# A graph-network kernel: a unit list of 220 places in place of 244, and edge lines packed in pairs

## The chip, the cores and the metric

The kernel runs on one core of a Trainium2 chip. The metric is the device time of one execution in microseconds; shown is the median of three runs. A profile is one further execution, recorded instruction by instruction.

## The reference

The input is 6250 nodes with 256 features each and 200000 edges (src, dst), sorted by dst. Three parts follow each other, each added to its input:

```
xn = layernorm(x)
h = xn @ W;  norm = dinv[src] * dinv[dst]
gnn = relu(segment_sum(h[src] * norm, dst) + b)
mix = linear attention, a GELU layer and two layer norms over xn
x = x + gnn + mix
x = x + ffn(layernorm(x))
```

The feed-forward part routes each node to one of 8 experts, with a capacity, and runs two float32 layers.

## The kernel before

A first block, `prepare` (L201), loads x, works out degrees and the table of scaled rows h in DRAM (`node_table`, L361: a high and a low half of 256 values each in float16, 1 KB a row), and the lists that the second block, `edges_to_output` (L909), goes by. The second block sums over the edges and computes the mix part in one stage, and the routing and the experts after it.

The edges are cut into 1563 chunks of 128. Half of them goes one way, half another, and the chip finds out from the data which half goes which way (`first_ok`, L519).

The **items** are pairs of a chunk and a pair of destination nodes, 19 tiles of 128. Each tile takes its edges' source and destination numbers by two indirect gathers of 512 B rows (`edges_of`, L1298), VectorE makes codes of them (`code`, L2061), and the stage's 608 steps build from these an adjacency of sources and items: one-hot tiles on VectorE (L2057), four matmuls (L1409), a cast on ScalarE (L1835), and then a dense product with the table held on chip (L1419).

The **units** are four chunks each, 196 in a half. A list of `NGI` places (L39) pairs a unit with a block of 128 destination nodes; since the edges are sorted, unit and block number together make the place. `unit_keys` and `unit_places` (L529, L549) work out which unit and which block a place has; the lines of a place's unit, 512 sources and 512 destinations, come by four gathers ahead of the stage (L1351), are coded (`line_codes`, L2137) and turned into `unit_src` and `unit_code`. For each place GpSimd then gathers 4 x 128 rows of the table into a ring of four buffers (`rows_of_unit`, L1308), VectorE builds a selection (L2121), ScalarE scales it (L2008), TensorE sums by eight matmuls (`unit`, L1563) into `p_nd`, and VectorE adds that to the block's sums (L2133).

All engines follow one list of steps written out by hand: step s builds one part of a tile, and the units and the parts of the mix are spread evenly over the steps. The units are at

```python
UNITS_FROM, UNITS_TO = 16, NV * SPV + 6        # 16 and 614
UNITS_FROM + i * (UNITS_TO - UNITS_FROM) // (NGI - 1)
```

GpSimd's program at a step issues the gathers of the place four further on, after a wait for the sum that frees the ring buffer. It also holds the two additions and products of the mix (L1320, L1326) and, every second tile, the gathers of edges. Steps up to some 115 hold the mix's sums of keys and values, the others its remaining parts. SP's queue carries the loads of `prepare`, the table stores behind a wait, and then the x rows of the mix.

Of the kernel before, what the change touches and what calls it, by code (L numbers as in the profile page):

```python
# [7 lines left out]
ALU = mybir.AluOpType  # L8
# [29 lines left out]
WIN2 = NUNIT - NWIN  # L38
NGI = NWIN + NBLK - 1  # L39
RING = 4  # L40
# [12 lines left out]
UNIT_EXP = 11  # L53
assert NGRP <= NBLK and SKIP <= NGD and NGI <= 2 * P and 2 * (NWIN // 2) == NWIN and NWIN // 2 <= P
assert SKIP * P <= NITEM - NGD * P + P - 1 and NGRP * P >= NITEM and (2 * SKIP + 1) == NGRP
H, DH = 8, C // 8
# [51 lines left out]
def build(nc, x, srcR, dstR, dstF, gW, gb, WqkvT, ln1g, ln1b, W1T, b1, W2T, b2, ln2g, ln2b, gateW, gateb,  # L108
          w1, fb1, w2, fb2, out):
    feats = nc.dram_tensor("node_features", (NPAD, ROW), F32, kind="Internal").ap()  # L110
    table = nc.dram_tensor("node_table", (NPAD, 2 * C), F16, kind="Internal").ap()
    mixed = nc.dram_tensor("mixed_rows", (NPAD, C), F32, kind="Internal").ap()

    with ExitStack() as top:
# [71 lines left out]
        dma_w = sem("dma_w")  # L186
        dma_table = sem("dma_table")

        prepare(nc, sb, ps, sem, locals())
# [11 lines left out]
def prepare(nc, sb, ps, sem, g):  # L201

    (x, dstR, dstF, table, acc, res, halves, item_chunk, item_dst, place_in, item_block, ncol, rstd, nmr, dinv, headmask,
     ident, col, eps_ln, wq_sb, w1t_sb, w2t_sb, dma_w, consts, v1, sqd) = (g[k] for k in (
        "x", "dstR", "dstF", "table", "acc", "res", "halves", "item_chunk", "item_dst", "place_in", "item_block", "ncol",
        "rstd", "nmr", "dinv", "headmask", "ident", "col", "eps_ln", "wq_sb", "w1t_sb", "w2t_sb", "dma_w",
# [16 lines left out]
    with ExitStack() as st:  # L223
# [28 lines left out]
        unit_row_f = sb("unit_row_f", [P, 2], st=st)  # L252
        first_ok = sb("first_ok", [P, 1], st=st)
        hist = sb("hist", [P, NGRP], st=st)
        totals = sb("totals", [NGRP, P], st=st)
# [76 lines left out]
        def _(sp):  # L332
# [21 lines left out]
            with nc.allow_non_contiguous_dma("small per-feature columns"):  # L354
                for k in ("b1", "ln1g", "ln1b"):
                    sp.dma_start(g["cols"][k][:], g[k].rearrange("(k p) -> p k", p=P)).then_inc(dma_w, 16)

            for gi in range(ND):
                lo, hi = known(gi)
                sp.wait_ge(low_ok, hi)  # L360
                sp.dma_start(table[lo * P:hi * P, :].rearrange("(b p) c -> p b c", p=P), halves[:, lo:hi, :]  # L361
                             ).then_inc(g["dma_table"], 16)
# [66 lines left out]
        def _(v):  # L429
# [99 lines left out]
            def unit_keys():  # L529
# [8 lines left out]
                link(V.tensor_scalar(head_key_i[:], head_key_i[:], 7, None, ALU.arith_shift_right))  # L538
                link(V.tensor_copy(head_key[:], head_key_i[:]))
                for t in range(2):  # L540
                    link(V.scalar_tensor_tensor(head_key[:, t:t + 1], head_key[:, t:t + 1], float(t * nw),
                                                node_n[0:nw, 0:1], ALU.add, ALU.add))
# [6 lines left out]
            def unit_places():  # L549

                v.wait_ge(head_ps, 1)
                link(V.tensor_copy(unit_f[:], p_blk[:, 404:406]))
                link(V.tensor_tensor(unit_blk[:], node_n[:, 0:2], unit_f[:], ALU.subtract))
                v.sem_inc(head_sb, 1)
# [354 lines left out]
def edges_to_output(nc, sb, ps, sem, g):  # L909

    (srcR, dstR, x, table, mixed, dma_table, unit_block, unit_row, unit_base, unit_sign, unit_from, acc, res, node16, item_chunk, item_dst, place_in, item_block, ncol, sqd, rstd, nmr, kvz, ident, col,
     wq_sb, w1t_sb, w2t_sb, dma_w, v1, headmask) = (g[k] for k in (
        "srcR", "dstR", "x", "table", "mixed", "dma_table", "unit_block", "unit_row", "unit_base", "unit_sign",
        "unit_from", "acc", "res", "halves", "item_chunk", "item_dst", "place_in", "item_block", "ncol", "sqd", "rstd",
# [29 lines left out]
    with ExitStack() as st:  # L944
# [19 lines left out]
        kr = yn  # L964
        src_e, dst_e = early.take("src_e", [P, P], I32), early.take("dst_e", [P, P], I32)
        high_e = early.take("high_e", [P, P], I32)
        wrong_e = early.take("wrong_e", [P, P])
        lines = Space(nc, g["res_at"], g["nodes_end"])
        line_src, line_dst = (lines.take(n, [P, 2, GU * P], I32) for n in ("line_src", "line_dst"))
        line_f, line_code = (lines.take(n, [P, 2, GU * P]) for n in ("line_f", "line_code"))  # L970
# [322 lines left out]
        def _(pool):  # L1293
# [4 lines left out]
            def edges_of(q):  # L1298

                wait(pool, coded_rows, q)  # L1300
                nc.gpsimd.indirect_dma_start(src_e[:], None, srcR,
                                             bass.IndirectOffsetOnAxis(item_chunk[:, q:q + 1], 0)
                                             ).then_inc(edge_rows, 16)
                nc.gpsimd.indirect_dma_start(dst_e[:], None, dstR,
                                             bass.IndirectOffsetOnAxis(item_chunk[:, q:q + 1], 0)
                                             ).then_inc(edge_rows, 16)
# [22 lines left out]
            def step(s):  # L1329
# [7 lines left out]
                for q in halves_at(s):  # L1337
# [4 lines left out]
                    if k == 0 and 0 <= c - 1 < NBLK:  # L1342
# [3 lines left out]
            nc.gpsimd.tensor_tensor(g["bias_b"]["b2"][:], g["bias_b"]["b2"][:], x1r[:, 1, :], ALU.add  # L1346
                                    ).then_inc(bias_sum, 1)
            edges_of(0)
            for h in range(2):
                for line, rows_l in ((line_src, srcR), (line_dst, dstR)):  # L1350
                    nc.gpsimd.indirect_dma_start(line[:, h, :], None,  # L1351
                                                 rows_l[0:NT * P].rearrange("(u c) e -> u (c e)", c=GU),
                                                 bass.IndirectOffsetOnAxis(unit_row[:, h:h + 1], 0)
                                                 ).then_inc(line_in, 16)
            edges_of(1)
# [684 lines left out]
        def _(v):  # L2040
# [20 lines left out]
            def code(q):  # L2061

                v.wait_ge(edge_rows, 32 * (q + 1))
                wait(v, turned_codes, q)
# [72 lines left out]
            def line_codes(h):  # L2137

                V.tensor_copy(line_f[:, h, :], line_src[:, h, :]).then_inc(line_ok, 1)
                v.wait_ge(line_ok, 2 * h + 1)  # L2140
                chain(V.tensor_scalar(line_src[:, h, :], line_dst[:, h, :], 1, None, ALU.arith_shift_right))
                chained()
                for c in range(GU):
                    chain(V.tensor_scalar(line_code[:, h, c * P:(c + 1) * P], line_src[:, h, c * P:(c + 1) * P],
                                          unit_sign[:, 0:1], unit_from[:, h, c:c + 1], ALU.mult, ALU.add))
                chained()
                chain(V.tensor_scalar(line_code[:, h, :], line_code[:, h, :], 0.0, float(P * P), ALU.is_lt, ALU.mult))
                chained()
                V.scalar_tensor_tensor(line_code[:, h, :], line_dst[:, h, :], unit_base[:, h:h + 1],
                                       line_code[:, h, :], ALU.subtract, ALU.add).then_inc(line_ok, 1)  # L2150

# [459 lines left out]
            for s in range(ONER - 1):  # L2611
                one_hots(s)
            v.wait_ge(line_in, 16 * 4)
            for h in range(2):
# [82 lines left out]
```

## Time and profile before

| | us |
|---|---|
| median of three runs | 2144.84 (2141.27 to 2151.53) |
| the profiled execution | 2149.81 |
| its span, first to last instruction | 2148.1 |
| TensorE busy in it | 1794.9 |
| VectorE busy | 1543.1 |
| GpSimd busy | 1290.5 |
| ScalarE busy | 1065.4 |

The busy times are shares of an average over different stages: the lists are made until some 121 us, the edge stage runs from 152 to 1640 us, routing until 1760 us, and the experts until the end. In the views L with a number is the line of the kernel, PE is TensorE, DVE VectorE, ACT ScalarE and POOL GpSimd. A wait is put down to the engine and line that released it; "issue" is a time in which the engine waited for nothing that the profile shows. A gather's row on POOL is its issuing alone; its landing stands with the DMA issues.

### The profile page before, as it was taken

How to read it: one execution, taken by the hardware profiler on the slowest of the kernel's cores; microseconds unless marked ns; L12 is line 12 of the kernel's file. 1: busy time of each engine (PE TensorE's matmuls, PEld its weight loads, DVE VectorE, ACT ScalarE, POOL GpSimd, SP SyncE). 2: the span in 40 equal slices, each digit the busy share in tenths (PEclk: the TensorE clock that was granted, in tenths of full speed). 3: DMA queues.
4: the chain of work that ended last, by engine and by line, in shares of the span. 5: the costliest groups of instructions: out<-in, count | busy, mean ns of one | idle time of the engine just before them, and what ended most of it. 6: DMA issues, size and time to landing. Idle time of an engine off the chain costs nothing.

```text
span 2148.1 us, 36489 instructions
## 1 busy us (share of the span) xinstructions
PE 1794.9 (84%) x11523; PEld 1381.8 (64%) x11523; DVE 1543.1 (72%) x4743; ACT 1065.4 (50%) x2345; POOL 1290.5 (60%) x1340
## 2 busy tenths in 40 slices
PE   7728888889888888887788888888887759999997
PEld 6515555556665666565566666666655749998997
DVE  7854444447787878777788778888864858877886
ACT  2425444545554555555455545545532556555553
POOL 7325455657777777777777777777771022433341
PEclk9759999999999999999999999999997569999999
DMA  6243333323333333333333333333337432232220
GB/s 200 67 133 93 89 89 89 101 87 99 106 106 108 104 106 104 108 105 100 109 101 107 105 103 107 107 108 106 101 109 255 138 106 64 84 97 69 78 80 8
DMA packets 132442, 222.03 MB, mean 103 GB/s; under 512 B 33747, under 2 KB 93742, under 8 KB 132132
## 3 DMA queue, kind: packets, MB, share of 16 engines
q0 software_dynamic: 56352, 148.09, 24.3%
q1 hardware_dynamic: 61412, 61.18, 8.9%
q10 hardware_dynamic: 14496, 10.53, 1.5%
q8 instruction: 91, 1.49, 0.3%
q14 instruction: 91, 0.75, 0.1%
HBM read 188.71 MB, written 33.77 MB: 104 GB/s over the span
## 4 chain that ended last, share of the span: by engine, by line
PE 38%; POOL 32%; issue 12%; DVE 7%; ACT 2%; DMA 2%; DVEq 0%; ACTq 0%; POOLq 0%; SPq 0%
POOL ring L1312 28%; PE p_m L1419 5%; PE p_q L1498 4%; PE p_y L1693 4%; PE p_s L1693 4%; PE p_b L1679 3%; PE p_b L1409 3%; PE p_nd L1572 2%; PE p_nd L1574 2%; PE p_q L1604 2%; PE p_m L1679 2%; PE p_nd L1679 2%; POOL x1r L1320 2%; PE p_y L1503 2%; POOL x1r L1326 1%
## 5 line engine op out<-in xcount | busy, mean ns | idle before, releaser
L1312 POOL DMA_INDIRECT ring<-node_table,unit_src x976 | 957.8, 981 | 397.0 <-issue 285.1
L1835 ACT CAST adj<-p_b 128x392 f16<-128x392 f32 x608 | 294.4, 484 | 575.1 <-PE p_b L1409 573.9
L2057 DVE TENSOR_TENSOR one_src<-iota,codes 128x512 bf16<-128x512 bf16 x608 | 274.6, 452 | 354.2 <-PE p_b L1409 350.5
L1419 PE MATMUL p_m<-node_halves,adj 128*128 128x512 f16 x1862 | 504.8, 389 | 3.0 <-DVE rows_v L2084 2.2
L1572 PE MATMUL p_nd<-ring,unit_sel 128*128 128x256 f16 x976 | 236.3, 281 | 100.5 <-DMA ring<-node_table,unit_src 48.6
L1409 PE MATMUL p_b<-one_edge,one_src 128*128 128x98 bf16 x2432 | 316.1, 267 | 2.7 <-ACT adj L1835 1.2
L1409 PEld LDWEIGHTS p_b<-one_edge,one_src 128*128 128x128 bf16 x2432 | 239.3, 116 | 78.2 <-issue 11.3
L1419 PEld LDWEIGHTS p_m<-node_halves,adj 128*128 128x128 f16 x1862 | 186.3, 104 | 131.5 <-issue 25.7
L1574 PE MATMUL p_nd<-ring,unit_sel 128*128 128x256 f16 x976 | 236.9, 281 | 0.0
L2057 DVE TENSOR_TENSOR one_edge<-iota,codes 128x392 bf16<-128x392 bf16 x608 | 234.2, 385 | 0.0
L1572 PEld LDWEIGHTS p_nd<-ring,unit_sel 128*128 128x128 f16 x976 | 112.2, 115 | 160.9 <-issue 103.7
L1386 POOL DMA_INDIRECT out_dram<-oo,slot_node x64 | 74.7, 1167 | 223.7 <-DVE oo L2525 196.5
L2008 ACT ACTIVATE unit_sel<-unit_sel 128x512 f16<-128x512 f16 x244 | 154.3, 632 | 12.9 <-DVE unit_sel L2121 12.7
L1368 POOL DMA_INDIRECT rows<-node_features,slot_row x64 | 72.2, 1128 | 140.1 <-DVE slot_node L2646 121.1
L1574 PEld LDWEIGHTS p_nd<-ring,unit_sel 128*128 128x128 f16 x976 | 112.6, 115 | 15.9 <-issue 2.0
L2133 DVE TENSOR_TENSOR acc<-acc,p_nd 128x256 f32 x244 | 101.3, 415 | 20.9 <-PE p_nd L1574 10.8
L2121 DVE TENSOR_TENSOR unit_sel<-iota,unit_code 128x512 f16<-128x512 bf16 x244 | 106.2, 435 | 0.0
L1498 PE MATMUL p_q<-wq_sb,xnT_m 128*128 128x512 f32 x196 | 100.1, 636 | 0.5 <-ACT xnT_m L1735 0.5
L1455 PE MATMUL p_t<-xnT_m,wq_sb 128*128 128x128 f32 x392 | 59.2, 298 | 32.5 <-ACT x1T L1764 31.9
L1693 PE MATMUL p_s<-w2h,hTh 128*128 128x256 f32 x256 | 75.6, 295 | 3.0 <-DVE hTl L2533 2.9
L1455 PEld LDWEIGHTS p_t<-xnT_m,wq_sb 128*128 128x128 f32 x392 | 51.5, 205 | 40.1 <-issue 40.1
L2533 DVE TENSOR_TENSOR hTl<-hbuf,hTh 128x978 fp32r<-128x978 f32 x64 | 75.4, 1178 | 2.2
(385 smaller groups left out, 3924.9 us busy)
## 6 DMA issues: line engine op xcount, KB each, us to landing
ring<-node_table,unit_src POOLq DMA_INDIRECT x976
xin<-in_x SPq DMA_DIRECT2D x98, 128.0 KB, 2.8
w1raw<-in_w SPq DMA_DIRECT2D x8, 1024.0 KB, 5.3
w2raw<-in_w SPq DMA_DIRECT2D x8, 1024.0 KB, 6.7
res<-in_x SPq DMA_DIRECT2D x7, 896.0 KB, 10.5
mixed_rows<-rows_out_m SPq DMA_DIRECT2D x49, 128.0 KB, 2.4
res<-mixed_rows SPq DMA_DIRECT2D x7, 896.0 KB, 11.0
node_features<-res ACTq DMA_DIRECT2D x20, 256.0 KB, 2.6
```

Source lines behind the costliest of these rows:

```text
L1312: nc.gpsimd.indirect_dma_start(ring[:, i % RING, c, :], None, table, bass.IndirectOffsetOnAxis(unit_src[:, i, c:c + 1], 0)).then_inc(lande ...
L1409: mm = pe.matmul(p_b[n % 2][:, u * HI2:(u + 1) * HI2], one_src[:, n % ONER, :, u], one_edge[:, n % ONER, :, u], start=True, stop=True)
L1419: mm = pe.matmul(p_m[:], adj[:, k % 2, h, :], node16[:, h, :], start=(h == 0), stop=(h == NBLK - 1))
L1455: pe.matmul(p_qr[:, m, :], wq_sb[:, a, m * P:(m + 1) * P], xnT[:, a, :], start=(a == 0), stop=(a == CH - 1))
L1498: pe.matmul(p_kv, xnT[:, a, :], wq_sb[:, a, C:3 * C], start=(a == 0), stop=(a == CH - 1))
L1572: pe.matmul(p_g[:, 0:C], unit_sel[:, i % 2, 1, :, c], ring[:, i % RING, c, 0:C], start=(c == 0), stop=False)
L1574: mm = pe.matmul(p_g[:, 0:C], unit_sel[:, i % 2, 0, :, c], ring[:, i % RING, c, C:2 * C], start=False, stop=(c == GU - 1))
L1679: mm = pe.matmul(e_f[c % 4][:, 0:NH[h]], w[:, a, j * P:(j + 1) * P], b[:, a, h * NH[0]:h * NH[0] + NH[h]], start=(q == 0), stop=(q == len( ...
L1693: mm = pe.matmul(e_y[t % 2][:, 0:C], h[:, j, t * P:(t + 1) * P], w[:, j, :], start=(q == 0), stop=(q == len(parts) - 1))
L1835: nc.scalar.copy(adj[:, n // SPV % 2, :, n % SPV * 2 * IB:(n % SPV + 1) * 2 * IB] .rearrange("p h (u r) -> p h u r", r=2), p_b[n % 2][:, 0 ...
L2008: nc.scalar.activation(unit_sel[:, i % 2, 1], unit_sel[:, i % 2, 0], ACT.Copy, scale=float(1 << UNIT_EXP)).then_inc(unit_scaled, 1)
L2057: V.tensor_tensor(tile[:, n % ONER], iota4[:, 0:m, :], codes[:, q % 2, a, at:at + IB].rearrange("p (m u) -> p m u", m=1) .broadcast_to([P, ...
```

## The change

The list of places begins at place 24 where the second half of the chunks goes by units (`first_ok` is 1), so that it holds 196 + 49 - 1 - 24 = 220 places. `unit_keys` takes the shift off the keys, `unit_places` adds it to the block number; everything else runs over the smaller `NGI`. And SP copies the source and destination lines into one DRAM tensor in which a chunk's two lines stand side by side: an edge tile then takes one gather of 1 KB rows in place of two of 512 B, and a half of the places' lines one gather of 4 KB rows in place of two of 2 KB. GpSimd waits for the copies (`dma_both`) before the first of these gathers.

```diff
...
 WIN2 = NUNIT - NWIN
-NGI = NWIN + NBLK - 1
+UFROM = 24
+NGI = NWIN + NBLK - 1 - UFROM
 RING = 4
...
 assert NGRP <= NBLK and SKIP <= NGD and NGI <= 2 * P and 2 * (NWIN // 2) == NWIN and NWIN // 2 <= P
+assert min((c // GU - WIN2) + (NGD * P - c) // (P // 2) for c in range((NCHUNK + 1) // 2, NCHUNK + 1)) >= UFROM
+assert max(c // GU + (SKIP * P - 1 - c) // (P // 2) for c in range((NCHUNK - 1) // 2 + 1)) < NGI
+assert (NCHUNK + 1) // 2 >= GU * WIN2 and (NCHUNK - 1) // 2 < GU * NWIN
 assert SKIP * P <= NITEM - NGD * P + P - 1 and NGRP * P >= NITEM and (2 * SKIP + 1) == NGRP
...
     table = nc.dram_tensor("node_table", (NPAD, 2 * C), F16, kind="Internal").ap()
+    edge_rows_d = nc.dram_tensor("edge_rows", (NT * P + 1, 2, P), I32, kind="Internal").ap()
     mixed = nc.dram_tensor("mixed_rows", (NPAD, C), F32, kind="Internal").ap()
...
         first_ok = sb("first_ok", [P, 1], st=st)
+        unit_shift = sb("unit_shift", [P, 1], st=st)
         hist = sb("hist", [P, NGRP], st=st)
...
 
+            for i, rows_l in enumerate((srcR, dstR)):
+                sp.dma_start(edge_rows_d[0:NT * P, i, :], rows_l[0:NT * P]).then_inc(g["dma_both"], 16)
+                sp.dma_start(edge_rows_d[NT * P:NT * P + 1, i, :], rows_l[NT * P:NT * P + 1]).then_inc(g["dma_both"], 16)
             for gi in range(ND):
...
                 link(V.tensor_copy(head_key[:], head_key_i[:]))
+                link(V.tensor_scalar(unit_shift[:], first_ok[:], float(UFROM), None, ALU.mult))
+                link(V.tensor_scalar(head_key[:], head_key[:], unit_shift[0:nw, 0:1], None, ALU.subtract))
                 for t in range(2):
...
                 link(V.tensor_copy(unit_f[:], p_blk[:, 404:406]))
-                link(V.tensor_tensor(unit_blk[:], node_n[:, 0:2], unit_f[:], ALU.subtract))
+                link(V.scalar_tensor_tensor(unit_blk[:], node_n[:, 0:2], unit_shift[:, 0:1], unit_f[:], ALU.add,
+                                            ALU.subtract))
                 v.sem_inc(head_sb, 1)
...
         kr = yn
-        src_e, dst_e = early.take("src_e", [P, P], I32), early.take("dst_e", [P, P], I32)
+        edge_e = early.take("edge_e", [P, 2, P], I32)
+        src_e, dst_e = edge_e[:, 0, :], edge_e[:, 1, :]
         high_e = early.take("high_e", [P, P], I32)
...
         lines = Space(nc, g["res_at"], g["nodes_end"])
-        line_src, line_dst = (lines.take(n, [P, 2, GU * P], I32) for n in ("line_src", "line_dst"))
+        line_e = lines.take("line_e", [P, 2, GU, 2, P], I32)
         line_f, line_code = (lines.take(n, [P, 2, GU * P]) for n in ("line_f", "line_code"))
...
                 wait(pool, coded_rows, q)
-                nc.gpsimd.indirect_dma_start(src_e[:], None, srcR,
-                                             bass.IndirectOffsetOnAxis(item_chunk[:, q:q + 1], 0)
-                                             ).then_inc(edge_rows, 16)
-                nc.gpsimd.indirect_dma_start(dst_e[:], None, dstR,
+                nc.gpsimd.indirect_dma_start(edge_e[:].rearrange("p a e -> p (a e)"), None,
+                                             edge_rows_d.rearrange("r a e -> r (a e)"),
                                              bass.IndirectOffsetOnAxis(item_chunk[:, q:q + 1], 0)
...
                                     ).then_inc(bias_sum, 1)
+            pool.wait_ge(dma_both, 16 * 4)
             edges_of(0)
             for h in range(2):
-                for line, rows_l in ((line_src, srcR), (line_dst, dstR)):
-                    nc.gpsimd.indirect_dma_start(line[:, h, :], None,
-                                                 rows_l[0:NT * P].rearrange("(u c) e -> u (c e)", c=GU),
-                                                 bass.IndirectOffsetOnAxis(unit_row[:, h:h + 1], 0)
-                                                 ).then_inc(line_in, 16)
+                nc.gpsimd.indirect_dma_start(line_e[:, h].rearrange("p c a e -> p (c a e)"), None,
+                                             edge_rows_d[0:NT * P].rearrange("(u c) a e -> u (c a e)", c=GU),
+                                             bass.IndirectOffsetOnAxis(unit_row[:, h:h + 1], 0)
+                                             ).then_inc(line_in, 16)
             edges_of(1)
...
 
-                v.wait_ge(edge_rows, 32 * (q + 1))
+                v.wait_ge(edge_rows, 16 * (q + 1))
                 wait(v, turned_codes, q)
...
 
-                V.tensor_copy(line_f[:, h, :], line_src[:, h, :]).then_inc(line_ok, 1)
+                by_chunk = line_f[:, h, :].rearrange("p (c e) -> p c e", c=GU)
+                dst_by_chunk = line_code[:, h, :].rearrange("p (c e) -> p c e", c=GU)
+                line_src, line_dst = line_e[:, h, :, 0, :], line_e[:, h, :, 1, :]
+                V.tensor_copy(by_chunk, line_src).then_inc(line_ok, 1)
                 v.wait_ge(line_ok, 2 * h + 1)
-                chain(V.tensor_scalar(line_src[:, h, :], line_dst[:, h, :], 1, None, ALU.arith_shift_right))
+                chain(V.tensor_scalar(line_src, line_dst, 1, None, ALU.arith_shift_right))
                 chained()
                 for c in range(GU):
-                    chain(V.tensor_scalar(line_code[:, h, c * P:(c + 1) * P], line_src[:, h, c * P:(c + 1) * P],
+                    chain(V.tensor_scalar(line_code[:, h, c * P:(c + 1) * P], line_e[:, h, c, 0, :],
                                           unit_sign[:, 0:1], unit_from[:, h, c:c + 1], ALU.mult, ALU.add))
...
                 chained()
-                V.scalar_tensor_tensor(line_code[:, h, :], line_dst[:, h, :], unit_base[:, h:h + 1],
-                                       line_code[:, h, :], ALU.subtract, ALU.add).then_inc(line_ok, 1)
+                V.scalar_tensor_tensor(dst_by_chunk, line_dst, unit_base[:, h:h + 1],
+                                       dst_by_chunk, ALU.subtract, ALU.add).then_inc(line_ok, 1)
 
...
                 one_hots(s)
-            v.wait_ge(line_in, 16 * 4)
+            v.wait_ge(line_in, 16 * 2)
             for h in range(2):
...
                 line_turned(2 * h)
```

## Rows read from the trace of the kernel before

**Rows 1.** Stages: length, busy us (instructions) of PE, PEld, DVE, ACT, POOL, granted clock, DMA.

```profile
152.00:480.00 328.00, 285.45 (x1592) 181.99 (x1593) 142.40 (x428) 155.68 (x409) 176.98 (x182) 0.97 0.32 92
480.00:1640.00 1160.00, 973.74 (x6703) 718.70 (x6702) 906.32 (x2997) 594.41 (x1283) 897.38 (x926) 0.96 0.37 107
520.00:680.00 160.00, 132.99 (x952) 99.57 (x953) 128.90 (x433) 86.82 (x185) 125.64 (x131) 1.00 0.36 105
700.00:1600.00 900.00, 758.46 (x5223) 562.66 (x5220) 721.23 (x2385) 470.96 (x1020) 708.16 (x730) 0.96 0.36 105
```

**Rows 2.** Chain of waits that ended last, 480 to 1640 us, shares by line.

```profile
by line: POOL ring L1312 51.2%; issue 18.1%; PE p_m L1419 5.3%; POOL x1r L1320 2.8%; POOL x1r L1326 2.7%; PE p_b L1409 2.3%; PE p_nd L1572 1.9%; PE p_nd L1574 1.7%; DMA ring<-node_table,unit_src 1.3%; PE p_t L1455 1.2%; POOL src_e L1301 1.0
```

**Rows 3.** GpSimd instructions, 480 to 1640 us: count, busy, mean ns, idle before.

```profile
L1312 POOL DMA_INDIRECT ring<-node_table,unit_src x800 | 786.7, 983 | 238.7 <-issue 228.1 <-PE p_nd L1574 7.8
...
L1304 POOL DMA_INDIRECT dst_e<-in_dstR,item_chunk x14 | 13.7, 978 | 4.3 <-issue 4.3
```

**Rows 4.** What GpSimd waited for, 480 to 1640 us: us, times, longest.

```profile
POOL ring L1312 <- issue: 228.1, 769, 0.3
POOL ring L1312 <- PE p_nd L1574: 7.8, 12, 4.8
```

**Rows 5.** What TensorE waited for, 480 to 1640 us: us, times, longest.

```profile
PE p_nd L1572 <- DMA ring<-node_table,unit_src: 48.6, 36, 3.2
PE p_t L1455 <- ACT x1T L1764: 31.9, 32, 2.2
...
PE p_nd L1572 <- issue: 16.7, 16, 2.2
```

**Rows 6.** Stages, the instructions of L1409 alone: TensorE matmuls, weight loads.

```profile
480.00:1640.00 1160.00, 256.55 (x1976) 194.41 (x1975) 0.96 0.37 107
520.00:680.00 160.00, 35.90 (x276) 26.96 (x276) 1.00 0.36 105
700.00:1600.00 900.00, 200.51 (x1544) 152.33 (x1544) 0.96 0.36 105
```

**Rows 7.** TensorE in order of time, one unit: start us, us.

```profile
1004.67 0.27 PE L1572 MATMUL p_nd<-ring,unit_sel 128*128 128x256 f16 x1
...
1005.55 0.52 PE L1409 MATMUL p_b<-one_edge,one_src 128*128 128x98 bf16 x4
```

**Rows 8.** GpSimd in order of time, first and last gather of the start.

```profile
128.59 0.99 POOL L1301 DMA_INDIRECT src_e<-in_srcR,item_chunk  x1
...
134.94 0.95 POOL L1351 DMA_INDIRECT line_dst<-in_dstR,unit_row  x1 [0.30 <-issue]
```

**Rows 9.** VectorE in order of time: key cast, first use of crow, first of the lines.

```profile
50.04 0.30 DVE L539 CAST head_key<-head_key_i 98x2 f32<-98x2 int32 x1
...
60.90 1.23 DVE L614 TENSOR_TENSOR less<-crow,node_n 128x1024 bf16<-128x1024 int32 x1
...
138.67 0.43 DVE L2139 CAST line_f<-line_src 128x512 f32<-128x512 int32 x1 [2.23 <-DMA line_dst<-in_dstR,unit_row]
```

**Rows 10.** DMA issues: median us from issue to landing.

```profile
src_e<-in_srcR,item_chunk POOLq DMA_INDIRECT x19, 2.6
...
line_src<-in_srcR,unit_row POOLq DMA_INDIRECT x2, 3.5
```

**Rows 11.** SP queue in order of time: last parameter load, first table store.

```profile
28.57 0.71 SPq L356 DMA_DIRECT2D col_ln1b<-in_ln1b  x1
83.64 0.37 SPq L361 DMA_DIRECT2D node_table<-node_halves  x1
```

**Rows 12.** DMA queue of software gathers: packets, MB, share of 16 engines.

```profile
q0 software_dynamic: 56352, 148.09, 24.3%
```

**Rows 13.** Ring gathers by stage: length, GpSimd busy us (instructions).

```profile
152.00:480.00 328.00, 171.12 (x176) 0.97 0.32 92
480.00:1640.00 1160.00, 786.72 (x800) 0.96 0.37 107
```

**Rows 14.** Ring gathers, 480 to 1640 us: ns min/median/max, first and last start.

```profile
L1312 POOL DMA_INDIRECT ring<-node_table,unit_src x800: 942/946/1737, 480.4 to 1622.3; - x160
```

More of the change, by code:

```diff
@@ L187, in build @@
         dma_table = sem("dma_table")
+        dma_both = sem("dma_both")
         prepare(nc, sb, ps, sem, locals())
@@ L201, in prepare @@
 def prepare(nc, sb, ps, sem, g):
-    (x, dstR, dstF, table, acc, res, halves, item_chunk, item_dst, place_in, item_block, ncol, rstd, nmr, dinv, headmask,
+    (x, srcR, dstR, dstF, table, edge_rows_d, acc, res, halves, item_chunk, item_dst, place_in, item_block, ncol, rstd, nmr, dinv, headmask,
      ident, col, eps_ln, wq_sb, w1t_sb, w2t_sb, dma_w, consts, v1, sqd) = (g[k] for k in (
-        "x", "dstR", "dstF", "table", "acc", "res", "halves", "item_chunk", "item_dst", "place_in", "item_block", "ncol",
+        "x", "srcR", "dstR", "dstF", "table", "edge_rows_d", "acc", "res", "halves", "item_chunk", "item_dst", "place_in", "item_block", "ncol",
         "rstd", "nmr", "dinv", "headmask", "ident", "col", "eps_ln", "wq_sb", "w1t_sb", "w2t_sb", "dma_w",
@@ L909, in edges_to_output @@
 def edges_to_output(nc, sb, ps, sem, g):
-    (srcR, dstR, x, table, mixed, dma_table, unit_block, unit_row, unit_base, unit_sign, unit_from, acc, res, node16, item_chunk, item_dst, place_in, item_block, ncol, sqd, rstd, nmr, kvz, ident, col,
+    (edge_rows_d, x, table, mixed, dma_table, dma_both, unit_block, unit_row, unit_base, unit_sign, unit_from, acc, res, node16, item_chunk, item_dst, place_in, item_block, ncol, sqd, rstd, nmr, kvz, ident, col,
      wq_sb, w1t_sb, w2t_sb, dma_w, v1, headmask) = (g[k] for k in (
-        "srcR", "dstR", "x", "table", "mixed", "dma_table", "unit_block", "unit_row", "unit_base", "unit_sign",
+        "edge_rows_d", "x", "table", "mixed", "dma_table", "dma_both", "unit_block", "unit_row", "unit_base", "unit_sign",
         "unit_from", "acc", "res", "halves", "item_chunk", "item_dst", "place_in", "item_block", "ncol", "sqd", "rstd",
```

## The prediction

> **What bounds the kernel now.** I read the stages first, then in the longest one who waits for whom.
>
> The busy time by stage [rows 1] shows two kinds of pace. From 152 to 480 us TensorE is busy 285.45 of 328 us (0.87) and GpSimd 177. From 480 to 1640 us TensorE is busy 973.74 of 1160 us (0.84), GpSimd 897.38: more than half of the run, and no engine looks full. The chain of waits over that stage [rows 2] says which one is: 51.2% is GpSimd's gather into the ring, and the 18.1% called issue is mostly the gap ahead of those gathers. The gaps come from the other views: in this stretch 800 gathers take 786.7 us, 983 ns each [rows 3], and GpSimd lost 228.1 us to issue ahead of 769 of them, at most 0.3 us each, but only 7.8 us to TensorE [rows 4]. It is never idle for want of a free ring place, so a gather costs (786.7 + 228.1) / 800 = 1.268 us, and a unit of four 5.07 us.
>
> TensorE's own waits [rows 5] show what this does to it: 48.6 us for a landing ring gather and 16.7 us at the same instruction without a known releaser, 65.3 us in all. Its other waits, of which that for ACT's x1T (31.9 us) is the longest, add up to some 120 us (1160 - 973.7 - 65.3): they lie between engines and don't go with the ring. The step builds two tiles of one-hots and four matmuls of L1409, so 1976 of these [rows 6] are 494 steps, 2.35 us each.
>
> **The shorter list.** The units are spread over the same steps 16 to 614, 220 in place of 244. 24 units leave, and their gathers, selection, scaling, eight matmuls and addition with them. I take them as even: the 800 gathers of this stage [rows 3] are 200 units, and a tenth less is 180, so 20 go here and 4 in the stage before.
>
> - GpSimd: 20 x 5.07 = 101.5 us. Nothing else queued there takes their place.
> - TensorE: the eight matmuls begin 0.11 us apart, the next instruction 0.88 us after the first [rows 7]: 20 x 0.88 = 17.6 us, and 4 x 0.88 = 3.5 us from 152 to 480 us, where TensorE and what it waits for set the pace and GpSimd's relief is worth nothing.
> - VectorE and ScalarE lose two and one instructions a unit; both have idle time in the stage [rows 1], so I count nothing.
>
> **One gather for an edge list's two lines.** Steady state: 14 gathers less here, (13.7 + 4.3) / 14 = 1.29 us each [rows 3], 18.0 us of GpSimd. That the gather fetches rows of 1 KB in place of 512 B I cost at nothing on GpSimd, since it issues as many rows; the landing isn't waited for, as the rows are fetched two tiles ahead. GpSimd is freed of 101.5 + 18.0 = 119.5 us.
>
> Before the edge stage the change also shortens a start. The first edge gather was issued at 128.59 us and the last of four line gathers at 134.94 us [rows 8], and VectorE began on the lines at 138.67 us, as the last landed [rows 9]. Two gathers in front and two of four go: the last line gather starts 3 x 1.27 = 3.8 us earlier. It carries 512 KB: the 64 KB gather landed in 2.6 us and the 256 KB one in 3.5 [rows 10], so 256 KB more take 1.2 us if the slope holds; gain 2.6 us (bounds: 3.8 if size is free, 0.3 if the landing doubles). That VectorE reads source and destination with a stride I take as free (bounds: nothing, and the 0.43 us of the first cast once more for each of some ten instructions, 4 us). Two small VectorE instructions are added to the keys, and one takes a third operand: 2 x 0.3 us by the cast at 50.04 us [rows 9], 0.6 us, the bounds being nothing and that. Start: 2 us less, between 4 less and 4 more.
>
> **The packing.** Four DRAM-to-DRAM copies go onto SP's queue behind the parameter loads, which end at 29.28 us, and before the table stores, the first of which SP issues at 83.64 us [rows 11]. SP has nothing to issue in these 54 us, so issuing is covered; the stores queue behind the copies' data only if these take longer than that. GpSimd's new wait for them sits before its first edge gather at 128.59 us, 99 us after the issue; behind it stand all the edge, line and ring gathers, and behind those VectorE's codes and TensorE's first transposes. No row shows such a copy. It moves 3328 rows of 512 B, 208 for each of 16 DMA engines. The nearest packets are those of the software queue: 24.3% of 16 engines for 56352 packets [rows 12] is 148 ns each, so 31 us. Bounds: hidden (nothing), and a copy that ends after 128.59 us, below. The crow gathers, on GpSimd at that time, are first read at 60.90 us [rows 9]: I cost sharing the DMA engines with the copies at nothing, and a few us if that cover is gone.
>
> **What is late next, and the sum.** GpSimd's 119.5 us don't all reach the end: TensorE follows with 17.6 us less work, without the ring waits, and with its 120 us of other waits. Ends for the 65.3 us of ring waits: all gone, or 25 us of them, the rest coming back as waits for ACT and VectorE, which then have less slack. I take three quarters, 49 us. The granted clock adds something: 0.96 from 700 to 1600 us, so mostly at the 2.4 GHz level with some time at 1.2, but 1.00 from 520 to 680 us [rows 1]. TensorE's busy time is 758.46 us for 1544 / 4 = 386 steps in the one, 132.99 us for 69 in the other [rows 1, 6]: 1.965 against 1.927 us, over 494 steps 19 us. These rows don't tell whether less waiting keeps it up: I take the middle, 10 (ends 0 and 19).
>
> Stage: 17.6 + 49 + 10 = 77 us, ends 43 and 102. As a check, TensorE would then be busy (973.7 - 27.6) / 1083 = 0.87, its share from 152 to 480 us, where it isn't held by GpSimd, which has 119.5 - 77 = 42 us in hand. With 3.5 and 2 us: 82 us off the profiled 2149.81 us (0.2% over the median of the runs, 2144.84), or 2067; scaled to the median 2062 us. The same with the ends gives 2036 to 2102.
>
> **Rivals.**
> - GpSimd still sets the pace. For: it is never idle now [rows 4], and TensorE waits no more than 36 times for a gather [rows 5]. Against: the check above. The stage loses the 119.5 us, in all 127: 2018 us.
> - The ring waits come back in full as other waits. For: they are a third of TensorE's idle time only, and 120 us of others stand. Then 17.6 + 3.5 + 2 = 23 us go: 2122 us.
> - Gathers grow as VectorE gets denser. In the rows the mean goes from 171.12 / 176 = 0.972 to 786.72 / 800 = 0.983 us between the two stages, as VectorE's busy share goes from 0.43 to 0.78 [rows 1, 13]; in the second the median is 946 ns and the longest 1737 [rows 14]. By that slope a share of 0.83 adds 0.002 us. It decides from the gather at which GpSimd's saving is used up: 119.5 us over 720 remaining gathers, 0.17 us each. Then the time stays at 2145. The Trainium skill (SBUF — State Buffer, in its section on SBUF's two separate sides) has a rule for this: a DMA issued from GpSimd can't write its descriptors while a VectorE instruction holds the port pair that the two share, and waits for its end. By that rule a gather that meets one such instruction more waits for the rest of it, and 0.17 us each would undo the gain; the trace agrees in that some gathers are long, but its slope is small.
> - Slower: the copies land late. Place: GpSimd's wait before its first edge gather. Price: every us past 128.59, one for one, since nothing later in the kernel can begin without the codes. It decides against the gain at 99 + 82 = 181 us of copying, 0.87 us a row, six times the 148 ns; at twice that, 2145 + 181 = 2326 us. Between 99 and 181 us it only eats the gain.
> - The change doesn't do what it says: ring gathers stay at 976, or 24 places are gathered elsewhere. The count is fixed when the program is written, so little speaks for it; 2145 us.
>
> **How the numbers follow.** Forecast 0.70, GpSimd's pace 0.15, waits that come back 0.09, slower gathers 0.02, late copies 0.03, no shorter list 0.01. A difference of 0.5% (11 us) is what a measurement of this kernel can tell from none. The first three are faster by more: 0.94; same 0.03, slower 0.03. The range takes the forecast's ends, 2036 to 2102, and GpSimd's pace: 2018 to 2102 us, leaving out the waits that come back and the rest.
>
> **What would show it.** 880 ring gathers, 19 edge gathers and 2 line gathers in the changed profile; about 720 ring gathers between the same steps and the ring waits of TensorE down from 65 us to some 16; GpSimd waiting for TensorE's p_nd by tens of us where it now waits 7.8; TensorE's busy share of the stage near 0.87. Chain: ring gathers no longer half of it. Wrong would be a chain still made of gathers, a gather well over 1 us, a wait of GpSimd before its first edge gather near 128 us, or a stage that keeps more than 1117 us of its 1160.

## Result and profile after

The changed kernel takes 2077.02 us (2074.97 to 2077.23) against 2145.52 us, medians of four runs each: ratio 0.9677, 95% interval 0.9652 to 0.9701. That is 69 us where 83 were forecast, inside the range. Its profiled execution spans 2075.2 us, the one before 2148.1.

Where the 73 us of the two spans lie shows in three instants of TensorE: the first product with wq, the last of the key sums, and the run of 32 dense matmuls that closes the long stage. TensorE of the kernel after, in order of time:

```profile
147.93 3.78 PE L1510 MATMUL p_q<-wq_sb,xnT_m 128*128 128x512 f32 x4 [0.52 <-ACT xnT_m L1747]
...
468.19 0.71 PE L1515 MATMUL p_y<-v,kf 106*128 106x130 f32 x4 [2.16 <-DVE kf L2270]
...
1552.32 7.07 PE L1431 MATMUL p_m<-node_halves,adj 128*128 128x512 f16 x32
```

Before, they stood at 152.08, 476.59 and 1627.02. So the start gives 4.2 us (forecast 2), the next stage 4.3 (3.5), the long stage 66.3 (1150.4 to 1084.1; forecast 77), and the rest loses 1.8. The shortfall is in the long stage. Its rows, with the columns of [rows 1] and in both kernels cut at these instants, first after:

```profile
468.20:1552.30 1084.10, 938.85 (x6518) 694.53 (x6519) 878.41 (x2944) 584.98 (x1262) 814.02 (x832) 0.97 0.35 101
```

and before:

```profile
476.60:1627.00 1150.40, 968.50 (x6679) 716.67 (x6680) 901.80 (x2983) 594.03 (x1282) 897.38 (x926) 0.96 0.36 105
```

TensorE's busy time fell by 29.7 us (forecast 17.6 + 10), its idle time by 36.7, from 181.9 to 145.3 (forecast 49). What it waits for now, 468 to 1552 us, against [rows 5]:

```profile
PE p_nd L1584 <- issue: 37.3, 35, 3.0
PE p_t L1467 <- ACT x1T L1776: 30.9, 33, 1.4
PE p_y L1498 <- ACT gT L1783: 21.5, 16, 3.4
PE p_t L1482 <- ACT xnT_m L1804: 19.9, 25, 1.8
...
PE p_nd L1584 <- DMA ring<-node_table,unit_src: 4.7, 3, 2.3
```

The wait for a landing gather is nearly gone (48.6 to 4.7). The one at the same matmul that the profile can't name rose from 16.7 to 37.3, but in part this is a change of name: in the kernel before, 480 to 1640 us, the matmul also waited under the name of ScalarE's scaling of the selection, and now no wait bears that name:

```profile
PE p_nd L1572 <- ACT unit_sel L2008: 10.7, 8, 2.4
```

GpSimd now waits, against [rows 4]; the gathers themselves, against [rows 3], are the second of the next two fences:

```profile
POOL ring L1324 <- issue: 190.4, 643, 0.3
POOL ring L1324 <- PE p_nd L1586: 67.0, 60, 4.1
```

```profile
L1324 POOL DMA_INDIRECT ring<-node_table,unit_src x720 | 719.3, 999 | 259.9 <-issue 190.4 <-PE p_nd L1586 67.0
...
L1315 POOL DMA_INDIRECT edge_e<-edge_rows,item_chunk x14 | 13.6, 972 | 3.5 <-issue 3.4
```

720 gathers as forecast, and 67.0 us of waiting for ring space where 7.8 stood. The chain of waits over the stage has moved from GpSimd (51.2% in [rows 2]) to TensorE:

```profile
by line: PE p_m L1431 16.8%; issue 10.7%; PE p_b L1421 8.8%; POOL ring L1324 5.9%; PE p_nd L1584 5.6%; PE p_nd L1586 5.0%; DVE one_edge L2069 4.4%; DVE one_src L2069 3.3%; PE p_y L1498 3.2%; PE p_t L1467 2.5%; DVE unit_sel L2133 2.1%; PE p_
```

One of the waits without a name, all engines in order of time:

```profile
568.58 0.42 DVE L2133 TENSOR_TENSOR unit_sel<-iota,unit_code 128x512 f16<-128x512 bf16 x1
...
569.89 0.16 DVE L2240 SCALAR_TENSOR_TENSOR nm<-mv,r 128x2 f32<-128x2 f32 x1
...
570.09 0.60 ACT L1789 ACTIVATE yn<-yn,nm,r 128x256 f32<-128x256 f32 x1 [2.57 <-DVE nm L2240]
570.60 0.61 ACT L2020 ACTIVATE unit_sel<-unit_sel 128x512 f16<-128x512 f16 x1
...
571.31 0.28 PE L1584 MATMUL p_nd<-ring,unit_sel 128*128 128x256 f16 x1 [2.96 <-issue]
```

The unit's eight matmuls begin as ScalarE ends its scaling of the selection. That scaling stands in ScalarE's queue behind a normalisation, which waited 2.57 us for VectorE; VectorE in turn built the selection only at 568.58. All 35 unnamed waits of this stage end in the same way, 0.09 or 0.10 us after a scaling does, and so do the 16 unnamed and the 8 named ones of the kernel before, within 0.13 us. So TensorE waited 27.4 us for the scaling before (16.7 + 10.7) and waits 37.3 now.

Reading: the path selection, scaling, matmul is started too late. The experiments had to show whether that, and not GpSimd, is what remains.

### The profile page after: what moved, and what is told of

Its sections match the earlier page's. It is cut to its first block, busy times and chain, and to the rows that moved or that the text cites. A ratio compares the mean times of both kernels' runs of the same rounds, so it can differ in the third digit from the quotient of the medians.

```text
span 2075.2 us, 35839 instructions
## 1 busy us (share of the span) xinstructions
PE 1760.3 (85%) x11331; PEld 1357.3 (65%) x11331; DVE 1516.2 (73%) x4697; ACT 1055.0 (51%) x2321; POOL 1190.1 (57%) x1223
## 4 chain that ended last, share of the span: by engine, by line
PE 56%; DVE 18%; issue 8%; ACT 5%; POOL 4%; DMA 2%; DVEq 1%; ACTq 0%; SPq 0%; POOLq 0%
PE p_m L1431 11%; PE p_b L1421 6%; PE p_q L1510 4%; PE p_y L1705 4%; PE p_s L1705 4%; PE p_nd L1584 4%; PE p_nd L1586 3%; POOL ring L1324 3%; PE p_b L1691 3%; DVE one_edge L2069 3%; DVE one_src L2069 2%; PE p_q L1616 2%; PE p_y L1498 2%; PE p_m L1691 2%; PE p_y L1515 2%
## 5 line engine op out<-in xcount | busy, mean ns | idle before, releaser
L1324 POOL DMA_INDIRECT ring<-node_table,unit_src x880 | 876.6, 996 | 434.1 <-issue 245.5
L2069 DVE TENSOR_TENSOR one_src<-iota,codes 128x512 bf16<-128x512 bf16 x608 | 265.1, 436 | 313.1 <-PE p_b L1421 305.8
L1584 PE MATMUL p_nd<-ring,unit_sel 128*128 128x256 f16 x880 | 212.0, 280 | 59.8 <-issue 41.2
L2069 DVE TENSOR_TENSOR one_edge<-iota,codes 128x392 bf16<-128x392 bf16 x608 | 240.5, 396 | 0.0
L1586 PE MATMUL p_nd<-ring,unit_sel 128*128 128x256 f16 x880 | 211.6, 279 | 0.0
L1584 PEld LDWEIGHTS p_nd<-ring,unit_sel 128*128 128x128 f16 x880 | 101.1, 115 | 106.5 <-issue 66.7
L2020 ACT ACTIVATE unit_sel<-unit_sel 128x512 f16<-128x512 f16 x220 | 139.0, 632 | 24.4 <-DVE unit_sel L2133 23.5
L1586 PEld LDWEIGHTS p_nd<-ring,unit_sel 128*128 128x128 f16 x880 | 101.3, 115 | 16.5 <-issue 1.6
L2145 DVE TENSOR_TENSOR acc<-acc,p_nd 128x256 f32 x220 | 91.4, 415 | 17.0 <-PE p_nd L1586 8.0
L2133 DVE TENSOR_TENSOR unit_sel<-iota,unit_code 128x512 f16<-128x512 bf16 x220 | 97.4, 443 | 0.0
L1467 PE MATMUL p_t<-xnT_m,wq_sb 128*128 128x128 f32 x392 | 54.8, 283 | 31.2 <-ACT x1T L1776 30.9
L1498 PE MATMUL p_y<-w2t_sb,gT 128*128 128x256 f32 x196 | 60.6, 437 | 21.5 <-ACT gT L1783 21.5
```

Of the source, the lines that this page charges most:

```text
L1324: nc.gpsimd.indirect_dma_start(ring[:, i % RING, c, :], None, table, bass.IndirectOffsetOnAxis(unit_src[:, i, c:c + 1], 0)).then_inc(lande ...
L1498: pe.matmul(p_y[:, 0:C], gT[:, a, :], w2t_sb[:, a, :], start=(a == 0), stop=(a == CH - 1))
L1584: pe.matmul(p_g[:, 0:C], unit_sel[:, i % 2, 1, :, c], ring[:, i % RING, c, 0:C], start=(c == 0), stop=False)
L1586: mm = pe.matmul(p_g[:, 0:C], unit_sel[:, i % 2, 0, :, c], ring[:, i % RING, c, C:2 * C], start=False, stop=(c == GU - 1))
L2020: nc.scalar.activation(unit_sel[:, i % 2, 1], unit_sel[:, i % 2, 0], ACT.Copy, scale=float(1 << UNIT_EXP)).then_inc(unit_scaled, 1)
L2069: V.tensor_tensor(tile[:, n % ONER], iota4[:, 0:m, :], codes[:, q % 2, a, at:at + IB].rearrange("p (m u) -> p m u", m=1) .broadcast_to([P, ...
```

## Experiments

Every ratio is to the kernel before on the same chip; 0.001 is 2.1 us, and a difference of two ratios is known to about 0.004. In the first four, G says that GpSimd's gathers set the pace, W that TensorE with its waits for VectorE and ScalarE does.

**Parts of the change.** The list of 220 places alone, edge lists fetched as before:

> The changed kernel without the packing: 220 places, but two gathers for an edge tile and four for the lines, no copies. Two theories of the changed kernel (2077 us). W: with 220 places TensorE and its waits for ScalarE and VectorE set the pace of the edge stage, and GpSimd has time in hand. G: GpSimd still sets it. The packing takes 14 x 1.29 = 18 us off GpSimd in the stage and some 2.4 us off its start. W: that is worth little in the stage, so 2079 to 2086 us here. G: all 18 us come back, 2077 + 20 = 2097 us.

0.9662 (0.9639 to 0.9685), 2081.93 us: no different from the whole change, though GpSimd has 14 edge gathers more in the long stage, which lasts 1083.2 us (whole change 1084.1). That is W. The packing alone, with `UFROM = 0`:

> The changed kernel with the list at 244 places (shift of 0 in place of 24): the packing alone. Both theories hold that GpSimd sets the pace at 244 places, so its 18 us and the start's 2 us show in full: 2145 - 20 = 2125 us. A third, that the packing is worth only its start at either length, gives 2143 us, and late copies would give more than 2145 us.

0.9918 (0.9894 to 0.9941): 18 us off, and the long stage drops by 17.9 us, as much as the 18.0 that [rows 3] give for 14 gathers. The same 18 us of GpSimd count in full with 244 places, and with 220 nothing of them can be measured.

**Half the gathers.** Two row gathers in a unit instead of four; the other two chunks read the first two's rows again, so the sums are of the wrong rows.

```diff
-                for c in range(GU):
+                for c in range(GU // 2):
...
-                    pe.matmul(p_g[:, 0:C], unit_sel[:, i % 2, 1, :, c], ring[:, i % RING, c, 0:C], start=(c == 0),
+                    pe.matmul(p_g[:, 0:C], unit_sel[:, i % 2, 1, :, c], ring[:, i % RING, c % 2, 0:C], start=(c == 0),
...
```

The product with the rows' other half is changed in the same way, and TensorE waits for two landings in place of four.

On the kernel after, then on the kernel before:

> The changed kernel with two gathers a unit in place of four: the rows of the third and fourth chunk of a unit are not fetched, those of the first two are multiplied twice, so TensorE, VectorE and ScalarE do the same work and GpSimd half of its gathers (the output is not the reference's). GpSimd is then far from the bound. W: only the ring's real lateness goes, 4.7 us of named and some of the 37.3 us of unnamed waits: 2055 to 2075 us. G: the stage drops to what the other engines need, 2040 us or less.

> The kernel before with two gathers a unit in place of four, in the same way (third and fourth chunk's rows not fetched; the output is not the reference's): 244 places of work on every engine but GpSimd. It splits the change in two: what GpSimd's relief gave and what the smaller work of the others gave. Both theories: the time of the half-gather kernel with 220 places plus TensorE's work for 24 units (21 us) and the start (2 us), so 2080 to 2098 us, that is, GpSimd's relief gave two thirds of the gain or more. If GpSimd did not set the pace before: 2130 us or more.

0.9558 (0.9532 to 0.9583) and 0.9755 (0.9724 to 0.9786). Relief of GpSimd is worth 53 us with 244 places and 26 with 220: less, as W says, but more than W allowed. The stage with 220 places and half the gathers:

```profile
472.00:1534.50 1062.50, 928.90 (x6519) 691.94 (x6520) 869.45 (x2944) 583.06 (x1262) 453.88 (x472) 0.98 0.20 59
```

Against the kernel after, the same matmuls take 10.0 us less and TensorE's idle time is 11.7 shorter. Its unnamed wait is still 37.3 us: that wait isn't for gathers. In the three runs so far with 220 places the wait for the scaling, named or not, is 37.3, 40.3 and 37.3 us (whole change, list alone, half the gathers), in the three with 244 places it is 27.4, 24.9 and 28.8 (before, packing alone, half the gathers). So the selection was late at 244 places too, and the wait grew with the shorter list, not with GpSimd's relief; how the list lengthens it isn't shown.

**The selection's path.** Scaling placed earlier in ScalarE's own step:

```diff
+                for i in units_at(n + SEL_LEAD - 1):
+                    unit_high(i)
                 for q in halves_at(n):
...
-                for i in units_at(n + SEL_LEAD - 1):
-                    unit_high(i)
```

> The kernel after with one move on ScalarE: the unit's selection is scaled ahead of the step's query-key and mixing work, not behind it (VectorE has built it a step before). Theory S (what is left of TensorE's waits ahead of a unit, 37.3 us in 35 waits without a named releaser, is for this scaling, queued behind ScalarE work that itself waits for VectorE): most of the 37 us goes, 20 to 37 us off, ratio to the kernel before 0.950 to 0.959 (the kernel after stands at 0.968). Rival G (GpSimd's gathers still set the pace and would take the gap): the waits come back as ring waits, not over 5 us off, 0.966 to 0.970. Rival Q (the scaling, 0.61 us, now stands ahead of the adjacency cast or the normalisations that TensorE waits for): no gain or slower, 0.968 to 0.978, with p_m, p_t or p_y waits grown.

0.9664 (0.9636 to 0.9692): nothing. The ratio would fit G better than Q, but the waits are Q's. TensorE and ScalarE, 469 to 1552 us:

```profile
PE p_t L1467 <- ACT x1T L1776: 45.7, 34, 3.3
PE p_y L1498 <- ACT gT L1783: 30.7, 22, 4.4
PE p_t L1482 <- ACT xnT_m L1804: 27.1, 31, 2.4
...
PE p_nd L1584 <- issue: 9.0, 16, 1.5
...
ACT unit_sel L2020 <- DVE unit_sel L2133: 42.7, 49, 4.4
```

The unnamed wait fell by 28.3 us, no ring waits came in its place (2.1 us are left of them), and the three for ScalarE's other work rose by 31.2. ScalarE now waits 42.7 us (23.5 in the kernel after) for VectorE's selection, with that other work behind it. So another place in ScalarE's queue doesn't help by itself. An earlier start of the whole path is the next thing to try, both engines one step earlier, with the same two buffers:

```diff
-        SEL_LEAD, ADD_LAG = 2, 1
+        SEL_LEAD, ADD_LAG = 3, 1
```

> The kernel after with the selection of a unit built by VectorE three steps ahead and scaled by ScalarE two steps ahead, one step earlier each. Theory S: a whole step of slack, so the 37 us of unnamed waits go as in the move alone or better, ratio 0.948 to 0.958. Rival G: 0.966 to 0.970. Rival B (two buffers are too few for the longer lead, VectorE waits for the unit's matmuls): VectorE shows waits of its selection line for p_nd of tens of us, and the time is not better than 0.968.

0.9456 (0.9429 to 0.9482), 2032.77 us: by the ratios 47 us less than the kernel after, the fastest of all versions that compute the whole. Stage, then TensorE's and GpSimd's waits, 469 to 1501 us:

```profile
460.40:1502.60 1042.20, 926.31 (x6518) 693.29 (x6519) 874.39 (x2943) 580.43 (x1262) 814.93 (x832) 0.98 0.36 105
```

```profile
PE p_t L1467 <- ACT x1T L1776: 31.6, 35, 1.4
PE p_y L1498 <- ACT gT L1783: 24.9, 19, 4.7
PE p_t L1482 <- ACT xnT_m L1804: 19.0, 25, 0.9
...
POOL ring L1324 <- issue: 202.9, 689, 0.3
...
POOL ring L1324 <- PE p_nd L1586: 7.2, 13, 1.8
```

Of the unnamed wait ahead of a unit 0.5 us is left, none of the others grew by more than 4 us, and GpSimd's wait for ring space is back at 7.2. The stage is 41.9 us shorter, by 29.4 us of TensorE's idle time and 12.5 of shorter matmuls. Two runs take the work away instead. Without the scaling, both halves of a row through the unscaled selection; then with the selection built and scaled for two units only and used again:

> The kernel after without the scaling: ScalarE's 220 scalings (0.6 us each) are left out and both halves of a row go through the unscaled selection, so the sum of the low halves has the wrong weight. Theory S: the unnamed waits go, and ScalarE has 130 us less to do, which also shortens the waits for gT, xnT_m and x1T (72 us together) a little: 30 to 50 us off, ratio 0.944 to 0.954. Rival G: 0.964 to 0.970. Rival D (the waits are for VectorE's building of the selection, not for the scaling): the unnamed waits stay, under another name, and the time is within 10 us of the kernel after, 0.963 to 0.970.

> The kernel after with the selection built and scaled for the first two units alone, and used again for all others: 218 comparisons on VectorE (0.45 us) and 218 scalings on ScalarE (0.6 us) are left out, and the rows go to wrong places. It prices what a unit costs on those two engines, which the prediction put at nothing. If that is right apart from the waits of theory S: like the run without the scaling. If VectorE's time lies on the path too (81 percent busy in the mix stage): 98 us of its work less shorten it further by 10 to 40 us, ratio 0.928 to 0.948. Rival G: 0.964 to 0.970.

0.9468 (0.9437 to 0.9499) and 0.9377 (0.9349 to 0.9406). D falls in its own terms: 45 us went although the building stayed. ScalarE's lighter load isn't what gave them, since TensorE's three waits for its other work stay at 72.1 us (72.3 in the kernel after). It is the sum of building, queueing and scaling that is too long for the lead; taking the scaling and its queue out of the path or giving the path a step more comes to the same. Leaving out the building too, 98 us of VectorE's work, gives 19 us more, so VectorE's time counts a little in itself.

**Is the lead worth this by itself?** The same edit on the kernel before:

> The kernel before (244 places, no packing) with the selection built three steps ahead: the edit that took 47 us off the kernel after (ratio 0.9456 against 0.9677), and nothing else. Theory G (at 244 places GpSimd set the pace, since it waited only 7.8 us for ring space in the mix stage; the selection became late only when the list was shorter): not over 12 us off, ratio 0.994 to 1.003. Rival L (the late selection cost as much before): 30 to 50 us off, 0.977 to 0.986.

0.9997 (0.9982 to 1.0011): nothing. Chain of waits over the stage, then TensorE's waits ahead of a unit's matmuls for gathers and for the scaling, 477 to 1631 us:

```profile
by line: POOL ring L1312 58.7%; issue 19.2%; POOL x1r L1320 3.2%; PE p_m L1419 3.1%; POOL x1r L1326 3.1%; PE p_b L1409 1.6%; PE p_nd L1572 1.4%; PE p_nd L1574 1.2%; POOL dst_e L1304 1.0%; POOL src_e L1301 1.0%; DMA ring<-node_table,unit_src
```

```profile
PE p_nd L1572 <- DMA ring<-node_table,unit_src: 71.9, 55, 3.4
...
PE p_nd L1572 <- ACT unit_sel L2008: 3.6, 3, 2.0
...
PE p_nd L1572 <- issue: 0.2, 1, 0.2
```

Waits for the scaling fell from 27.4 to 3.8 us (3.6 named, 0.2 not), and ring waits rose from 48.6 to 71.9: 76.0 us became 75.7. Behind GpSimd's pace a late selection costs nothing. This is G for the kernel before, shown, but for one part of it: the selection didn't become late only with the shorter list.

**What bounds the version with the longer lead.** Without the packing:

> 220 places with the longer lead and without the packing: one run more for the 19 second edge gathers, some 24 us of GpSimd's time, 18 of them in the mix stage. Theory G (with the longer lead GpSimd waits only 7.2 us for ring space, so it sets the pace again and its time counts again): 8 to 20 us slower than the same kernel with the packing (0.9456), ratio 0.949 to 0.955. Rival T (the pace is TensorE's and VectorE's, the packing stays worth nothing): 0.943 to 0.948.

0.9508 (0.9481 to 0.9536): 11 us slower than with it, with the long stage at 1056.3 us against 1042.2. In its chain the ring gathers are back:

```profile
by line: POOL ring L1317 20.7%; PE p_m L1424 13.3%; issue 10.7%; PE p_b L1414 6.6%; DVE one_edge L2062 4.2%; PE p_nd L1577 3.7%; PE p_nd L1579 3.6%; DVE one_src L2062 3.2%; PE p_t L1460 2.1%; PE p_y L1491 1.7%; PE p_s L1436 1.6%; PE p_q L14
```

With half the gathers:

> The kernel after with the longer lead and two row gathers in a unit instead of four (the other two chunks of a unit read the first two's rows again, so the sums are of the wrong rows). Theory G: GpSimd is what bounds the longer-lead kernel, so halving its gathers gives more than the 26 us that it gave with the shorter lead: 25 to 45 us off, ratio 0.925 to 0.934. Rival T: less than 15 us, 0.938 to 0.946.

0.9338 (0.9307 to 0.937): 25 us off, at the edge of what G said and just outside T. But G expected more than the 26 us that this edit gave with the shorter lead, and it isn't more, so this run alone doesn't show that GpSimd counts for more than before. The packing does: 11 us, where it had given nothing. GpSimd's time counts again, though not alone. A fourth step of lead:

> The kernel after with the selection built four steps ahead. Theory G: TensorE had no unnamed wait left ahead of a unit with three steps, so a fourth is worth nothing: 0.943 to 0.948, and GpSimd's wait for ring space stays under 15 us. Rival B (two buffers do not carry the longer lead, as a unit comes every 2.7 steps): VectorE waits for the unit's matmuls, 0.949 or slower. Rival S (slack is still short at three): 0.935 to 0.942.

0.9517 (0.9491 to 0.9543): 13 us slower than three. The sign is B's, its mechanism isn't seen: VectorE shows no wait for a unit's matmuls at its selection. GpSimd waits 25.2 us for ring space, where G expected less than 15. What the rows show is ScalarE's, 465 to 1517 us, and the stage:

```profile
ACT unit_sel L2020 <- DVE unit_sel L2133: 33.0, 36, 2.6
```

```profile
465.20:1519.10 1053.90, 935.17 (x6518) 696.79 (x6519) 876.09 (x2943) 583.94 (x1261) 815.59 (x832) 0.97 0.36 104
```

ScalarE waits 33.0 us for the selection (12.4 with three steps), and of the stage's 11.7 us more, 8.9 are busy time of the same matmuls. Why stays open.

## Why the prediction came out as it did

**GpSimd bounds the kernel before: right**, by three runs (18 us for 18 us of gathers, 53 for half of them, 0 for the lead).

**GpSimd is freed of 119.5 us and has 42 in hand: right in kind.** 880 ring gathers in all, 720 in the stage, 14 edge gathers, 67.0 us of waiting for ring space. The gather's mean grew from 983 to 999 ns where the slope gave 2 ns. VectorE's share rose from 0.78 to 0.81 beside it. The 16 ns are 11.5 us over 720 gathers, on an engine that waited 67. With the longer lead and VectorE's share at 0.84 the mean was 1005 ns, with half the gathers on top 1014, so it isn't crowding among gathers. The port rule of the Trainium skill (SBUF — State Buffer, in its section on SBUF's two separate sides), by which GpSimd can't write a gather's descriptors while a VectorE instruction holds the shared ports, would lengthen gathers in this direction. No run here shows which instruction a gather waited for.

**TensorE's unit work and clock: right.** 161 matmuls fewer are 20 units, 17.6 us; busy time fell by 29.7, so 12 us came from shorter matmuls, with the stage's granted clock at 0.97 where it had been 0.96. The 10 taken for this were the middle of a range for want of rows, so that they come near is luck.

**The ring waits: the step that failed.** The sum took the 65.3 us of [rows 5] as one kind and let three quarters, 49 us, go. They were two kinds. The 48.6 named waits fell by 43.9. The 16.7 unnamed were waits for the scaling of the selection, and 10.7 more of these stood, by name, among the other waits that the prediction left as they were; together they rose by 9.9. So 34 us went at this matmul, and TensorE's idle time fell by 36.7 where 49 were forecast. These 12 us, less 2 us of busy time saved beyond the forecast, are the shortfall of the stage. The prediction's sign for it, waits down from 65 us to some 16, missed too: they are 42.0. Its other signs came, the number of gathers, TensorE's share of 0.87 and a chain without GpSimd.

**VectorE and ScalarE at nothing: the reason given doesn't hold.** Both do have idle time, but each unit needs them one after the other within a fixed lead. What 20 units less of their work gave by itself wasn't measured. With the lead at three steps 47 us more go. The rival of GpSimd's pace priced its case at 127 us off (its own terms, 119.5, 3.5 and 2, add up to 125); with that lead the whole comes to 117, and GpSimd, busy for 814.9 us and losing some 206 to issue, has 1021 of the stage's 1042 us filled. So that rival named a floor that the change opened, and the late selection kept the kernel from it. The rival in which waits come back happened in a small part, 9.9 us.

**The start: the working held.** The gathers after, GpSimd in order of time:

```profile
125.96 0.72 POOL L1358 TENSOR_TENSOR bc_b<-bc_b,x1r 128x256 f32<-128x256 f32 x1 [3.26 <-DMA x1r<-in_ln1b]
126.83 0.99 POOL L1315 DMA_INDIRECT edge_e<-edge_rows,item_chunk  x1
128.13 0.95 POOL L1363 DMA_INDIRECT line_e<-edge_rows,unit_row  x1 [0.30 <-issue]
129.38 0.94 POOL L1363 DMA_INDIRECT line_e<-edge_rows,unit_row  x1 [0.30 <-issue]
```

The first edge gather stands 1.76 us earlier than in [rows 8], by something ahead of it that these runs don't settle; the last line gather 5.56, so 3.8 by the change, as worked out. The 1.76 us are luck. Of the 4.2 us of the start 2.4 are left for the gathers (forecast 2.6); the 0.6 us for added key instructions don't show. No wait for the copies stands at 126.83: they were hidden.

**The packing as a whole.** Its GpSimd time was put into the freed sum. In the kernel after, the long stage is no shorter for it, and the few us at the start are too little for the run without the packing to tell. It pays 18 us with 244 places and 11 with the longer lead.

## What to carry to other kernels

When the bounding engine is relieved, list what each following instruction waits for at its own place. Follow even a small, unnamed wait to its end, and look at what other engines finish just then: here it was the same instruction each time. Work started with a fixed lead that is too short cost nothing behind the slow engine, and set the pace when that engine was relieved. Test such a lead on the old kernel too; there it was worth 0, on the new one 47 us. A saving on an engine counts in full only while that engine sets the pace, so the same edit can give 18 us, nothing, and 11 us in three versions of one kernel.

## What the runs showed of the hardware

The copies within DRAM were far quicker than the 31 us estimated from gather packets. DMA issues of the kernel after, with KB and median us to landing:

```profile
edge_rows<-in_srcR SPq DMA_DIRECT2D x1, 832.0 KB, 8.8
edge_rows<-in_dstR SPq DMA_DIRECT2D x1, 832.0 KB, 6.0
```

A gather's time on GpSimd doesn't follow its rows' size: 978 ns with rows of 512 B [rows 3], 972 with 1 KB, 940 to 950 with the 4 KB of the unit lines. The same 6518 matmuls took 938.9 us in the kernel after and 926.3 us with the longer lead, at a mean granted clock of 0.97 and 0.98, so mostly at the 2.4 GHz level in both. TensorE's idle time alone doesn't order them: with four steps of lead it was idle 118.7 us and they took 935.2 (clock 0.97), with half the gathers 133.6 us and 928.9 (0.98).
